# Reordering the work around the first scans, the gate and the last channel tile of a conditioned attention and Mamba kernel

### What does this kernel compute?

```python
ada = jnp.einsum('bc,ec->be', jax.nn.silu(c), ada_w) + ada_b
shift, scale, gate = jnp.split(ada, 3, axis=1)
xn = _layernorm(x, ln_g, ln_b) * (1.0 + scale[:, None, :]) + shift[:, None, :]
x_in, z = jnp.split(xn @ in_proj_w.T, 2, axis=-1)          # 512 -> 1024 each
u = silu(causal depthwise conv, 4 taps, of x_in + conv_b)
dt_r, B, C = jnp.split(u @ x_proj_w.T, [64, 80], axis=-1)  # 16 states
dt = softplus(dt_r @ dt_proj_w.T + dt_proj_b)
h = h * exp(dt * A) + (dt * u) * B                         # scan over 512 tokens
y = sum over the 16 states of h * C, + u * D_param, then * silu(z)
out = x + gate * (y @ out_proj_w.T)
```

### What does the change do?

- The order of the first products through the two shared banks becomes P, Z0, T0, D1, Z1. Of Z0 only the first of four matmuls is ahead of the scans. T0 comes directly behind the spreading of B, and ScalarE copies it out ahead of the first decays. The rest of Z0, then D1 and Z1, follow the turned product of unit 1 (`turned_times_b(1)`). ScalarE copies Z0 out at unit 0 and Z1 at unit 2 (before at unit 4).
- x_proj's partial products are no longer taken two tiles behind in_proj: products 0 and 1 stand behind in_proj of tiles 5 and 6, products 2 to 7 behind that of tile 7. The broadcast of the gate by TensorE stands behind x_proj, and VectorE copies x_proj's result ahead of the gate's.
- The gate's row sums (w_gate times the condition, summed along the row) go from GpSimd (multiply) and ScalarE (sum) to VectorE: four `matvec` calls, two behind token block 0 and two behind token block 3 of the second norm.
- In the last tile the state sums of units 0 to 5 are transposing matmuls as in the other tiles. ScalarE copies the bank out, `turn_last` turns it back with four matmuls into another bank, where unit 6 is then added.

```diff
@@ -180,7 +180,7 @@
 
 
 
-        FIRST = ["P", "Z0", "T0", "Z1", "D1"]
+        FIRST = ["P", "Z0", "T0", "D1", "Z1"]
         LONG = [[], ["Z2"], ["Z3"], ["Z4", "Z5"], ["Z6", "Z7"], ["A0", "A1"], ["A2", "A3"], ["M2", "M3"]]
         Y_AT, T_AT, D_AT, LAST_O = 4, 6, 7, ["B0", "B1"]
 
@@ -221,6 +221,8 @@
             if name == "D0":
                 return S["first_dt_mm"], 1
             return filled[number[name] % 2], number[name] // 2 + 1
+
+        last_bank, TURNED_TO = bankA[:, 1, :], UN - 3
 
         def o_bank(t):
             return bank_of(LAST_O[t]) if t < 2 else dtu if t == 2 else bankA[:, 0, :]
@@ -243,9 +245,10 @@
 
         LAST = CT * UN - 1
 
-        FIRST_Z_AT = (0, 4)
-        GATE_AT = CT - 1
-        GATE_FROM = 3
+        FIRST_Z_AT = (0, 2)
+        P_BEHIND = [[], [], [], [], [], [0], [1], [2, 3, 4, 5, 6, 7]]
+        GATE_BEHIND = [[0, 1], [], [], [2, 3]]
+        gate_in = [S["wgate_in"]] * 2
         EMB_BEFORE_K = 4
         ADA_BEHIND_V, ADA_BEHIND_Y = [[], [0], [1], [2]], [3, 4, 5, 6, 7]
         block = ctx.enter_context(nc.Block())
@@ -479,23 +482,15 @@
                     for k in range(DT):
                         high(bankA[:, j % 4, :], block_of(winx_hi, j), rows_of(xmT_hi), k)
                     low(bankA[:, j % 4, :], (block_of(winx_lo, j), rows_of(xmT_hi)), (block_of(winx_hi, j), rows_of(xmT_lo)), DT).then_inc(S["in_mm"], 1)
-                if j == GATE_AT:
-
-                    pe.wait_ge(S["gate_done"], 1)
-                    for m in range(DT):
-                        mm = pe.matmul(gate_bank[:, m * P:(m + 1) * P], gatev[:, m:m + 1].to_broadcast([P, P]), ident[:, :], start=True, stop=True)
-                    mm.then_inc(S["gate_mm"], 1)
-                if j >= 2:
-                    pe.wait_ge(S["u_done"], j - 1)
-                    run("P", [j - 2])
+                for i in P_BEHIND[j]:
+                    pe.wait_ge(S["u_done"], i + 1)
+                    run("P", [i])
+            pe.wait_ge(S["gate_done"], 1)
+            for m in range(DT):
+                mm = pe.matmul(gate_bank[:, m * P:(m + 1) * P], gatev[:, m:m + 1].to_broadcast([P, P]), ident[:, :], start=True, stop=True)
+            mm.then_inc(S["gate_mm"], 1)
             pe.wait_ge(S["winz_in"], 16)
-
-            pe.wait_ge(S["u_done"], CT - 1)
-            run("P", [CT - 2])
-            run("Z0", [0, 1])
-            pe.wait_ge(S["u_done"], CT)
-            run("P", [CT - 1])
-            run("Z0", [2])
+            run("Z0", [0])
             pe.wait_ge(*is_evacuated("P"))
             run("D0", [0])
 
@@ -513,10 +508,7 @@
                 mm = pe.transpose(gate_bank[:, t * XP:(t + 1) * XP], xd[0:XP, t * P:(t + 1) * P], ident[0:XP, 0:XP])
             mm.then_inc(S["bT_mm"], 1)
             spread_b(1)
-            run("Z0", [3])
             run("T0", [0])
-            run("Z1", range(DT))
-            run("D1", [0])
 
             def late_o(t, c):
                 pe.wait_ge(S["gate_folded"], c + 1)
@@ -545,20 +537,32 @@
                 elif k == 0:
                     pe.wait_ge(*is_evacuated("D0"))
                 pe.wait_ge(S["hc_done"], u + 1)
+                last = UN - 1 if c < CT - 1 else TURNED_TO
                 for n in range(NU):
-                    if c < CT - 1:
+                    if k <= last:
                         for t in range(TT):
                             mm = pe.matmul(ybank[:, t * P:(t + 1) * P], work[u % WR][:, n, t * P:(t + 1) * P], ident[:, :], is_transpose=True,
-                                           start=(k == 0 and n == 0 and t == 0), stop=(k == UN - 1 and n == NU - 1 and t == TT - 1))
+                                           start=(k == 0 and n == 0 and t == 0), stop=(k == last and n == NU - 1 and t == TT - 1))
                     else:
-                        mm = pe.matmul(ybank, ident[:, :], work[u % WR][:, n, :], start=(k == 0 and n == 0), stop=(u == LAST - 1 and n == NU - 1))
+                        mm = pe.matmul(last_bank, ident[:, :], work[u % WR][:, n, :], start=False, stop=(u == LAST - 1 and n == NU - 1))
                 mm.then_inc(S["reduced"], 1)
+
+            def turn_last():
+
+                pe.wait_ge(S["yT_sb"], CT)
+                pe.wait_ge(S["scanned"], LAST)
+                for t in range(TT):
+                    pe.matmul(last_bank[:, t * P:(t + 1) * P], yT_sb[:, t * P:(t + 1) * P], ident[:, :], start=(t == 0), stop=False)
 
             for c in range(CT):
                 for k in range(UN):
                     u = c * UN + k
                     if u < LAST and not on_dve(u + 1):
                         turned_times_b(u + 1)
+                    if u == 0:
+                        run("Z0", range(1, DT))
+                        run("D1", [0])
+                        run("Z1", range(DT))
                     if u >= LAG:
                         reduce(u - LAG)
                     if k // 2 < len(LONG[c]):
@@ -577,14 +581,13 @@
                         for o in range(HALF, MIDDLE):
                             late_o(t, o)
 
-            for u in range(LAST - LAG + 1, LAST - 1):
-                reduce(u)
+            reduce(LAST - 2)
+            turn_last()
             for t in (0, 1):
                 late_o(t, MIDDLE)
             reduce(LAST - 1)
             pe.wait_ge(S["bx_done"], dve_products(LAST))
             late_o(2, MIDDLE)
-            pe.wait_ge(S["scanned"], LAST)
             late_o(3, MIDDLE)
             for t in range(TT):
                 late_o(t, CT - 1).then_inc(S["o_mm"], 1)
@@ -658,10 +661,6 @@
                                bias=column("conv_b", j)).then_inc(S["conv_a"], 1)
                 if j:
                     conv_silu(j - 1)
-                m = j - GATE_FROM
-                if 0 <= m < DT:
-                    act.wait_ge(S["gate_times"], m + 1)
-                    act.activation(w_gate[:, m, :], w_gate[:, m, :], ACT.Identity, accum_out=gatev[:, m:m + 1]).then_inc(S["gate_col"], 1)
             conv_silu(CT - 1)
 
             def evacuate(name, out):
@@ -704,6 +703,7 @@
             act.wait_ge(S["ada_done"], 2 * DT)
             to = NU * ON_DVE.index(SPREAD[1])
             act.activation(b_bc[:, to:to + NU, :], spread_rows[1], ACT.Identity).then_inc(S["spread_copied"], 1)
+            evacuate("T0", dtuT[:, 0, :])
 
             for c in range(CT):
                 for k in range(UN):
@@ -731,8 +731,6 @@
                     if u in FIRST_Z_AT:
                         j = FIRST_Z_AT.index(u)
                         evacuate(f"Z{j}", sz[:, j, :])
-                    if u == 0:
-                        evacuate("T0", dtuT[:, 0, :])
                     if c and k == EVACUATE_T_AT:
                         evacuate(f"T{c}", dtuT[:, c % 2, :])
                     if c and k == EVACUATE_Y_AT:
@@ -753,6 +751,8 @@
                         flat = sz[:, tiles[0]:tiles[-1] + 1, :].rearrange("p c t -> p (c t)")
                         act.activation(flat, flat, ACT.Silu).then_inc(S["sz_done"], 1)
                         act.preload_act_table_set("natural_log_exp_and_others")
+            act.wait_ge(S["reduced"], LAST - 1)
+            act.activation(yT_sb, ybank, ACT.Identity).then_inc(S["yT_sb"], 1)
 
         @block.vector
         def _(dve):
@@ -888,8 +888,12 @@
                 if t % 2:
                     normalise(2, xh, x_sb, t - 1, S["xh_done"])
                     normalise(2, xh, x_sb, t, S["xh_done"])
+                for m in GATE_BEHIND[t]:
+                    matvec(gatev, w_gate, m, gate_in, S["gate_col"])
                 if t == 2:
                     xmT_parts(0)
+            dve.wait_ge(S["gate_col"], DT)
+            dve.tensor_tensor(gatev[:, :], gatev[:, :], cols[:, col["b_gate"]:col["b_gate"] + DT], ALU.add).then_inc(S["gate_done"], 1)
             xmT_parts(1)
 
             for j in range(CT):
@@ -899,10 +903,10 @@
                     dve.scalar_tensor_tensor(u[:, s:T], bankA[:, j % 4, 0:T - s], column("conv_w", 4 * j + 3 - s), u[:, s:T],
                                              ALU.mult, ALU.add).then_inc(S["conv_tap"], 1)
                     dve.wait_ge(S["conv_tap"], 3 * j + s)
+            dve.wait_ge(*is_filled("P"))
+            dve.tensor_copy(xd[0:XP, :], bank_of("P")[0:XP, :]).then_inc(is_evacuated("P")[0], 1)
             dve.wait_ge(S["gate_mm"], 1)
             dve.tensor_copy(gate_bc, gate_bank).then_inc(S["gate_sb"], 1)
-            dve.wait_ge(*is_filled("P"))
-            dve.tensor_copy(xd[0:XP, :], bank_of("P")[0:XP, :]).then_inc(is_evacuated("P")[0], 1)
 
 
             def make_dtu(c):
@@ -997,7 +1001,7 @@
                 dve.scalar_tensor_tensor(y, y, column("d_par", CT - 1), w[:, 0, :], ALU.mult, ALU.add).then_inc(S["hc_last"], 1)
                 dve.wait_ge(S["hc_last"], 3 * half + 3)
                 dve.wait_ge(S["reduced"], LAST)
-                dve.tensor_tensor(y, y, ybank[:, ts], ALU.add).then_inc(S["y_raw"], 1)
```

(9 more changed lines are left out.)

### What does the profiler show before the change?

One profiled execution on the slowest core, in us unless ns is written; L12 is line 12 of the kernel. 1 busy time (PEld: TensorE's weight loads), 2 busy tenths in 40 slices (PEclk: granted clock), 3 DMA queues, 4 the chain that ended last, 5 costly groups with the idle time before them and its releaser, 6 DMA issues.

```text
span 388.3 us, 4119 instructions; the slowest of 8 cores (382.4 to 389.0 us)
## 1 busy us (share of the span) xinstructions
PE 321.8 (83%) x1458; PEld 232.6 (60%) x1458; DVE 316.2 (81%) x322; ACT 189.3 (49%) x356; POOL 242.3 (62%) x140
## 2 busy tenths in 40 slices
PE   7999997799599999196869749949959769778996
PEld 3888787347477535175637637736756655765442
DVE  5689962868684563999999999999999999999746
ACT  3716836421255545544695547578566355433200
POOL 3395329214600043787998989978977988887520
PEclk9988888888778888567977987978969969768887
DMA  8999989200000566700000000000000000000002
GB/s 216 331 323 290 327 290 363 79 0 2 0 3 0 189 227 270 243 0 0 2 0 0 0 2 1 0 2 0 0 3 0 0 2 0 0 3 0 0 0 108
DMA packets 6197, 31.77 MB, mean 82 GB/s; under 512 B 705, under 2 KB 833, under 8 KB 4130
## 3 DMA queue, kind: packets, MB, share of 16 engines
q1 hardware_dynamic: 6032, 31.39, 24.6%
q10 hardware_dynamic: 146, 0.13, 0.1%
HBM read 30.40 MB, written 1.11 MB: 81 GB/s over the span
## 4 chain that ended last, share of the span: by engine, by line
PE 23%; DVE 16%; issue 10%; ACT 4%; DVEq 0%
DVE arena L985 11%; PE bankA L537 6%; PE bankB L554 4%; PE bankB L551 4%; DVE arena L933 3%; PE bankB L450 3%; PE bankB L453 3%; PE bankB L524 3%; ACT bankA L729 2%; DVE arena L939 1%; DVE bankB L914 1%; ACT L754 1%; ACT decay L729 1%; ACT arena L754 1%; PE bankA L524 1%
## 5 line engine op out<-in xcount | busy, mean ns | idle before, releaser
L1091 POOL TENSOR_TENSOR arena<-arena 128x1024 f32<-128x1024 f32 x63 | 151.4, 2404 | 39.4 <-DVE arena L985 39.4
L985 DVE TENSOR_TENSOR_SCAN arena<-bankA,arena 128x1024 f32<-128x1024 f32 x48 | 109.3, 2280 | 0.2 <-ACT bankA L729 0.2
L729 ACT ACTIVATE bankA<-arena,neg_a 128x511 f32<-128x511 f32 x96 | 62.0, 678 | 74.1 <-DVE arena L985 74.1
L537 PE MATMUL bankA<-arena 128*128 128x128 f32 x256 | 46.7, 358 | 38.2 <-DVE arena L985 28.5
L537 PEld LDWEIGHTS bankA<-arena 128*128 128x128 f32 x256 | 44.1, 266 | 48.4 <-issue 33.1
L551 PEld LDWEIGHTS bankB<-ident,arena 128*128 128x128 f32 x448 | 58.1, 155 | 12.7 <-issue 8.9
L551 PE MATMUL bankB<-ident,arena 128*128 128x128 f32 x448 | 63.8, 294 | 2.3 <-ACT arena L740 2.3
L933 DVE TENSOR_TENSOR arena<-bankB,arena 128x1024 f32<-128x1024 f32 x47 | 56.7, 1207 | 0.8
L985 DVE TENSOR_TENSOR_SCAN arena<-decay,bankA 128x1024 f32<-128x1024 f32 x16 | 36.5, 2283 | 13.9 <-PE bankA L537 7.1
L453 PE MATMUL bankB<-arena,w_inz 128*128 128x512 f32 x64 | 32.0, 624 | 1.5 <-ACT arena L670 1.5
L780 DVE SCALAR_TENSOR_TENSOR arena<-arena 128x1024 f32<-128x1024 f32 x16 | 25.2, 1606 | 2.5 <-issue 2.5
(11 more groups left out here) (160 smaller groups left out, 535.4 us busy)
## 6 DMA issues: line engine op xcount, KB each, us to landing
arena<-bc_d SPq DMA_DIRECT2D x13, 512.0 KB, 12.6
arena<-in_w_emb SPq DMA_DIRECT2D x4, 1024.0 KB, 21.0
arena<-in_w_ada SPq DMA_DIRECT2D x4, 1024.0 KB, 31.5
w_inx<-in_w_inx SPq DMA_DIRECT2D x1, 2048.0 KB, 18.1
arena<-in_w_gate SPq DMA_DIRECT2D x1, 2048.0 KB, 7.8
w_inz<-in_w_inz SPq DMA_DIRECT2D x1, 2048.0 KB, 14.6
arena<-in_w_out SPq DMA_DIRECT2D x1, 2048.0 KB, 7.6
arena<-in_x SPq DMA_DIRECT2D x4, 256.0 KB, 4.1
```

What stands on the lines that cost most here:

```text
L537: mm = pe.matmul(slot[u % SLOTS][:, n, t * P:(t + 1) * P], dtuT[:, c % 2, t * P:(t + 1) * P], b_diag[p][:, t, n, :], start=True, stop=True)
L729: e = act.activation(decay_of[:, n, 1:T], dt[:, c % DTS, 1:T], ACT.Exp, scale=neg_a[:, s:s + 1])
L985: dve.tensor_tensor_scan(flat(work[u % WR]), flat(decay_of), flat(put_in), 0.0, ALU.mult, ALU.add).then_inc(S["scanned"], 1)
L1091: pool.tensor_tensor(work[u % WR], work[u % WR], c_bc[:, NU * k:NU * (k + 1), :], ALU.mult).then_inc(S["hc_done"], 1)
```

### How long did it take before?

| what | before |
|---|---|
| time, median of 3 runs | 397.11 us (394.95 to 398.21) |
| profiled execution: its time | 391.56 us |
| profiled execution: span of the cores | 382.4 to 389.0 us |
| granted TensorE clock of the cores | 0.822 to 0.853 |
| PE busy | 321.8 us (83%) |
| DVE busy | 316.2 us (81%) |
| ACT busy | 189.3 us (49%) |
| POOL busy | 242.3 us (62%) |
| 130 to 160 us of core 7: PE, DVE busy | 26.87, 15.71 us |
| 190 to 370 us of core 7: PE, DVE busy | 142.84, 172.14 us |
| 370 to 389 us of core 7: PE, DVE busy | 15.85, 9.61 us |

### Faster or slower?

Change in run time: -4.3%.

The changed kernel took 382.41 us, median of 4 executions (378.9 to 386.48), beside 397.62 us (394.95 to 398.21) for the kernel before: a ratio of 0.957, interval 0.946 to 0.968. A second comparison on another chip gave 379.38 us against 394.43, and a ratio of 0.971, interval 0.966 to 0.976. In some executions of either kernel a pair of cores or more has a mean granted TensorE clock near 0.80 instead of 0.85 and spans about 10 us more; the medians contain such executions, and the ratios mean to leave them out. By the second ratio the change is worth about 11 us.

The account below looks back on a forecast made before the run. TensorE was taken to set the pace from in_proj's end to the second scan, then VectorE's scans, with VectorE waiting for TensorE again in the last tile. 2.3 + 2.1 + 3.6 - 0.9 = 7.1 us off 397.1 gave 390.0 us, range 386.5 to 394.0.

Parts of the forecast that it names:

- the gate's row sums: On VectorE: four row sums of 1.6 us, 6.4 in all, nearly all hidden behind waits for TensorE; 0.9 us counted lost.
- the last tile: State sums of eight short instructions (1.23 us) instead of four (2.27) shorten VectorE's waits for TensorE: 3.6 us net won.
- x_proj behind in_proj: Ahead of D0 on TensorE: x_proj's end 3.7 us earlier, about 1.4 given back, 2.3 us net won.
- the second scan: Its 6.45 us wait for the turned product shrinks by 2.1 us; ScalarE's decays then wait for Z0's copy.
- the other three terms: Gains ahead of D0 (2.3 us), at the second scan (2.1) and in the last tile (3.6).
- The named danger: Row sums delay token blocks by all 6.4 us and the second scan wins nothing: 397.6 us; no chance of its own.

### Why the prediction missed: the direction was right, the size too small

The forecast was 390.0 us from 397.1, 7.1 us less. Measured were 382.41 us beside 397.62 in the first comparison and, on another chip, 378.3 to 379.9 us against 389.3 to 393.2 where every core's mean clock was above 0.835: a ratio of 0.971, about 11 us. Stage by stage the traces give 10.3 us, the sum of four gains, each found in its place: 3.6 us ahead of the convolution, because GpSimd's multiplies of the gate's weights no longer block VectorE's casts; 2.0 net from there to the first scan; 2.1 net from the first scan to the ninth; 2.6 in the last tile. VectorE sets the pace from the ninth scan to the 61st, 175.6 us before and after, so all that is won ahead of it reached the end.

- **The step that failed: the gate's row sums.** The forecast saw them as four row sums added to VectorE and counted 0.9 us lost. They were hidden (1.22 us each, and VectorE still waited 2.30 us for ScalarE behind the last two), and the work of GpSimd that they replaced had cost about 3.4 us. In the kernel before, GpSimd's four multiplies (9.54 us) made two of VectorE's casts 1.94 and 2.43 us long instead of 0.29, so that four casts took 4.70 us from the first's start to the last's end instead of 1.66, and TensorE waited 4.4 us in all for them, instead of 1.1, to begin in_proj's second half. With the multiplies merely held back until the casts were over, all on the same engines, the ratio to the kernel before was 0.990 (interval 0.985 to 0.994), and cores with a mean clock above 0.835 spanned 381.0 us instead of 384.7. With the row sums on VectorE alone it came out the same (0.989, interval 0.982 to 0.997). With the multiplies put back into the changed kernel it lost about 3 us. The step is 4.5 us off (0.9 lost against 3.6 won in the stretch to the first convolution, as the mean over the cores). That is more than the 3.2 us between the forecast's 7.1 and the stages' 10.3; the last tile (1.0) and x_proj (0.3) were forecast too large. The page's costliest groups do not list these casts, and the group's mean, 0.76 us over eight, hides the two long ones; a timeline of the stretch from which work is taken, both engines side by side, shows them.
- **Right in kind, 0.3 us too large: x_proj behind in_proj.** The forecast was x_proj's end 3.7 us earlier (the two products that it takes from in front of it last 3.5) and 1.4 given back by the gate's broadcast and the Z0 matmul ahead of D0; measured 3.1 to 3.3 and 1.3.
- **Right: the second scan.** The forecast was that 2.1 us of the 6.45 that VectorE waited for TensorE's turned product are won. Measured 2.55, of which 0.5 is given back from the third scan to the ninth. The wait that remains, 3.90 us, ends with ScalarE's decays behind the copy of Z0, as the forecast had it.
- **Mis-sized: the last tile.** The forecast was 3.6 us net from shorter state sums; measured 2.6: 1.3 ahead of unit 61's scan and 1.3 behind the last scan. Its waits of 2.92 and 5.84 us were read on core 7, whose granted clock was 0.81 there. On the six cores at 1.00, which is 2.4 GHz, they were 1.50 and 2.77, so the first could give no more than that. Its prices for a unit's state sum, 2.27 and 1.23 us, were also read at 0.81 (their difference, 1.04, gives 2.1 and 4.2 us for two and four units, where the forecast has 1.8 and 3.6). At 1.00 a unit's sum took 1.72 us before and 0.88 after, so four units give 3.4, less 1.9 for the copy and the turning back. On cores 6 and 7 of that execution the two stretches were 1.4 and 3.1 us longer than on the other six, which is the clock and not the change.
- **The start.** The 397.1 us are the median of three executions, and the profiled one took 391.56. In later comparisons the kernel before took 389 to 393 us where no core had a mean clock below 0.82, but for one of 396.93 in which two cores spanned 393 us at 0.841, and 394 to 406 us where some had. No clocks are on record for the first three, so it is argued only, not shown, that they were of the second kind; it would account for the first ratio, 0.957, lying below the second, 0.971. A gain of 10 to 11 us from 397.1 would have ended at 386 to 387.
- **The chances.** 0.80 for faster was well founded and did not hang on the failed step: the other three terms, forecast at 8.0 us, brought 6.7. The named danger, row sums that hold up the token blocks, did not come. That the time fell by more than forecast is no merit of the forecast: it came from a cost in the kernel before that it did not see.

The Trainium skill, in SBUF — State Buffer, section "Who interferes with whom", says that a copy, cast or tensor_scalar of VectorE in a two-port mode and a GpSimd instruction exclude each other, and that "Whoever issues first gets the shared pair for the whole instruction". The trace agrees: the cast that began 0.11 us behind a multiply of 2.39 us took 2.43 us and ended 0.15 us behind it, where the same cast takes 0.29 with GpSimd idle. By the same section a VectorE instruction with at most one SBUF input outside those modes does not contend; the convolution's taps, one input from PSUM, took 2.32 us for three with and without GpSimd's multiplies beside them.

### What carries over to other kernels?

Before work is moved from one engine to another, look at the timeline of both engines at the place it leaves. An instruction several times as long as its twin shows a collision that a group's mean hides. Then ask what waits for it: here the long normalise cost nothing and two long casts cost 3.4 us. Delaying the other engine's work by one wait may be the whole remedy. When a stretch is priced by TensorE's durations, read the granted clock of the core they come from, and take a core at the clock that most cores have. Sum by stages over all cores: when the parts add up (10.3 us of stage medians against 10.8 for the whole stretch on cores without the low clock), what is left of a larger ratio is most likely not the change.

### What did the runs show of the hardware?

- A VectorE instruction that starts while a GpSimd multiply runs ends just behind it: the normalise took 2.60 us instead of 0.54 and ended 0.29 us behind the multiply's end, two casts took 1.94 and 2.43 us instead of 0.29 and ended 0.14 and 0.15 us behind it. So the four multiplies, one right behind the other, held each of these three instructions up for no longer than one multiply lasts. GpSimd hardly pays: its four multiplies took 9.54 us so and 9.39 us beside the convolution. The cost falls on the one that comes second.
- The low clock comes in pairs of cores (0 and 1, 2 and 3, 4 and 5, 6 and 7): wherever a core had a mean clock below 0.82, its neighbour's was within 0.02 of it. In the profile before, cores 6 and 7 had a granted clock of 0.81 in the last tile and cores 4 and 5, on the same die, 1.00. In the second comparison one execution of the kernel before had means of 0.791 and 0.795 on cores 2 and 3 (392.8 and 393.6 us) and 0.844 to 0.857 on the others (380.8 to 383.5 us). One execution of the changed kernel with the gate put back went the other way: means of 0.903 and 0.916 on cores 4 and 5 (371.2 and 368.3 us) and 0.845 to 0.857 on the others (374.8 to 379.9 us). The Trainium skill, in TensorE: Matmul & The Clock Gate, Part 1, tells of a current limiter that takes the whole die to 13/16 of the clock, 0.81. The level agrees with the trace. The extent does not in this profile: two cores of a die were at 0.81 while its other two had the full clock.
